# Splitting the late weights on VectorE, two pieces in each of six heads

## The chip, the core and the metric

The kernel runs on one core of one Trainium2 chip. The metric is device time in microseconds (us) of one execution. The core has TensorE (PE, matrix products into the accumulator banks "ps"), VectorE (DVE), ScalarE (ACT), GpSimd (POOL) and SyncE (SP, which issues most DMAs). Each engine takes its own instructions strictly in order and waits on semaphores for the others.

## The reference

One transformer block with adaptive layer norm, for x of shape (2, 2048, 512), 16 heads of 32 columns, and an MLP of width 1024:

```python
ada = silu(c) @ Wada + bada                      # shifts, scales, gates
h = _ln(x) * (1.0 + scale_msa) + shift_msa
q, k, v = h @ Wq + bq, h @ Wk + bk, h @ Wv + bv  # each (2, 2048, 16, 32)
scores = einsum('blhe,bshe->bhls', q, k)
A = softmax(scores / sqrt(32), axis=-1)
out = einsum('bhls,bshd->blhd', A, v)
x = x + gate_msa * (out @ Wo + bo)
h2 = _ln(x) * (1.0 + scale_mlp) + shift_mlp
x = x + gate_mlp * (gelu(h2 @ W1 + b1) @ W2 + b2)
```

Everything is fp32. The kernel gets near fp32 accuracy from TensorE's faster rounded type by splitting each operand into a rounded part ("hi") and the remainder ("lo" = whole minus hi), and adding three products.

## The kernel before, in words

There are three stages. The first (until about 355 us) computes the modulation, the layer norms and q, k, v. The second is attention: 32 pairs of batch and head, called heads 0 to 31 here, one after another. The third, from about 2000 us, is the output projection and the MLP.

**A head of attention** has 16 steps, one for each tile of 128 keys. In a step PE computes four tiles of scores (128 keys by 512 queries) in four parts each (hi times hi, lo times hi, hi times lo, minus the row's maximum: lines 1335, 1337, 1339, 1344), and, in the same step, four tiles of plain scores of the *next* head (line 1323, "max tiles"), from which DVE takes row maxima (line 1059, 128x512 to 128x1). ACT turns each score tile into probabilities (line 849), PE multiplies these by the values (line 1357, four matmuls) and sums the probabilities of 6 of the 16 tiles (line 1348); POOL adds up the other ten (line 693, two additions of 128x1024 a tile).

**Banks.** Scores, max tiles and sums share seven banks. Which tile goes into which bank is a table made ahead of time (`bank_table`, names `USES`). Before PE writes a bank, it waits until the previous content was read (`bank_free`): by ACT for scores ("S"), by DVE for max tiles ("M"), by ACT for sums ("D"). In a step the four max tiles go out in two pairs: rows 2 and 3 near the step's start, rows 0 and 1 in its last part. In most steps one bank serves the first pair's first tile and then the second pair's second tile. At step 5 of head 5 the table has:

```python
"max": [(1, ('S', 340), 419), (6, ('M', 417), 420), (6, ('S', 338), 417), (3, ('M', 415), 418)]
```

Each entry is a bank, what it held before, and the tile's own number; the entries stand for rows 0, 1, 2, 3. DVE reads them in the order 417, 418, 419, 420 (`quad`). So tile 420 (row 1) can't be computed before DVE has read tile 417, the first of the same step.

**The late weights.** Wo and W1 (12 pieces of 128x512) are wanted only in stage three. They are fetched and split during attention through the two halves of a small buffer, `tmp3`. For piece k: SP loads it (`load_late`, at the end of SP's work for a head), ACT writes the rounded part (`split_late_hi`, line 809, after the exponentials of step 11), and POOL writes the remainder (`split_late_lo`, line 698, ahead of its additions of the following head). One piece belongs to each of heads 0 to 11. A half of `tmp3` is loaded again when both parts of the piece before it in that half are done (`late_hi`, `late_lo`). DVE has no work with these pieces before the change.

Of the kernel before, what the change touches and what calls it, by code (L numbers as in the profile page):

```python
# [19 lines left out]
F32 = mybir.dt.float32  # L20
F32R = mybir.dt.float32r
ALU = mybir.AluOpType
# [93 lines left out]
def block_kernel(nc, x, cT, wq, wk, wv, wo, w1, w2, wada, bqT, bkT, b1T, badaT, bada, bv, bo, b2, out):  # L116
# [7 lines left out]
    with ExitStack() as ctx:  # L124
        def sb(name, shape, dt=F32):
            return ctx.enter_context(nc.sbuf_tensor(name, shape, dt))

        def sem(name):
            return ctx.enter_context(nc.semaphore(name))
# [61 lines left out]
        tmp3 = sb("tmp3", [P, 2, D])  # L191
# [52 lines left out]
        late_in = [sem(f"late_in{i}") for i in range(2)]  # L244
        late_hi = sem("late_hi")
        late_lo = sem("late_lo")
# [84 lines left out]
        def rows_of(w, c0):  # L331
# [14 lines left out]
        late = [(wo[k * P:(k + 1) * P, :], [wo_r[:, s, k, :] for s in range(2)]) for k in range(KC)]  # L346
        late += [(w1[k * P:(k + 1) * P, at:at + D], [w1_r[:, s, k, at:at + D] for s in range(2)])
                 for k in range(KC) for at in range(0, FF, D)]
        LATE_STEP = 11
        N_CONST = 5  # L350


# [21 lines left out]
        def _(sp):  # L374
# [110 lines left out]
            def load_hi(g, u):  # L485
                load_q(q_hi[u], qk_hi, g, hi_in[u])
                load_k(k_hi[u], qk_hi, g, hi_in[u])

            def load_v(g, u):
                sp.dma_start(v_sb[u], v_dram[:, g * DH:(g + 1) * DH].rearrange("(t p) d -> p t d", p=P)).then_inc(lo_in[u], 16)  # L490

            def load_lo(g, u):
                load_q(q_lo[u], qk_lo, g, lo_in[u])
                load_k(k_lo[u], qk_lo, g, lo_in[u])
# [15 lines left out]
            def load_sums(g):  # L510

                done = (USES[g + 1][1]["sums"] if g + 1 < G else USES_END)[-1][3]
                for b in range(2):
                    sp.wait_ge(sums_out[b], 16 * sums_before(done + 1, b))
                sp.dma_start(sums_c[:], sums_dram[g * ND:(g + 1) * ND, :].rearrange("n (p x) -> p n x", x=NT)).then_inc(sums_in, 16)
# [3 lines left out]
                sp.wait_ge(rec_ok, g + 1)  # L519
                sp.dma_start(rec_dram[g:g + 1, :].rearrange("o (p x) -> (o p) x", x=NT), rec_c[:]).then_inc(rec_out, 16)  # L520

            def load_late(k):

                if k >= 2:
                    sp.wait_ge(late_hi, k - 1)
                    sp.wait_ge(late_lo, k - 1)
                sp.dma_start(tmp3[:, k % 2, :], late[k][0]).then_inc(late_in[k % 2], 16)

            def head(g):

                sp.wait_ge(b_mm, g * FILLS)
                if g + 2 < G:
                    load_hi(g + 2, (g + 2) % HI_BUF)
                load_sums(g - 1)
                sp.wait_ge(pv_mm, START + g * NT)
                load_lo(g + 1, (g + 1) % TWO)
                load_v(g + 1, (g + 1) % TWO)
                store_rec(g - 1)
                put_max(g + 1, (g + 1) % TWO)
                store_head(g - 1, (g - 1) % TWO)  # L540
                if g + 1 < len(late):
                    load_late(g + 1)


# [19 lines left out]
            load_hi(1, 1)  # L564
            sp.wait_ge(ada_mm, ADA)
            load_late(0)
            sp.wait_ge(qkv_mm, NCHUNK * MM_CHUNK)
            load_v(1, 1)
# [85 lines left out]
        @block.gpsimd  # L654
        def _(pool):
            nc.gpsimd.memset(ident[:], 0.0).then_inc(ident_ok, 1)
            pool.wait_ge(ident_ok, 1)
            nc.gpsimd.affine_select(out=ident[:], in_=ident[:], compare_op=ALU.not_equal, fill=1.0, base=0,
                                    pattern=[[-1, P]], channel_multiplier=1).then_inc(ident_ok, 1)
            nc.gpsimd.memset(minus_half[:], -0.5).then_inc(ident_ok, 1)  # L660
            pool.wait_ge(ident_ok, 3)

            def root(n, wait, added, done):

                pool.wait_ge(wait, (n + 1) * TT)
                nc.gpsimd.tensor_tensor(var_eps[:], var_eps[:], mv[:, :, 1], ALU.add).then_inc(added, 1)  # L666
                pool.wait_ge(added, n + 1)
                nc.gpsimd.tensor_tensor(rstd[:], var_eps[:], minus_half[:], ALU.pow).then_inc(done, 1)

            nc.gpsimd.memset(minus_r[:].bitcast(F32), -1.0).then_inc(minus_ok, 1)  # L670
            pool.wait_ge(minus_ok, 1)
            with pool.Fori(0, NCHUNK) as n:
                root(n, mv_ok, eps_ok, rstd_ok)
            for n in (3, 4):
                _, src, (hi, lo) = w_pieces[n]
                pool.wait_ge(w_hi, n + 1)
                nc.gpsimd.tensor_tensor(lo, src, hi.bitcast(F32), ALU.subtract).then_inc(w2_lo, 1)
            pool.wait_ge(w2_lo, 2)

            def sum_probs(g, between={}):  # L680

                pool.wait_ge(den_mm, START + g)
                for k in range(NADD):
                    t = POOL_TILES[k + 1]
                    if t in between:
                        between[t]()
                    for h in range(HALVES):
                        pool.wait_ge(exp_ok, START + g * FILLS + t * NQ + (h + 1) * NQ // HALVES)
                        at = slice(h * L // HALVES, (h + 1) * L // HALVES)
                        if k:  # L690
                            pool.wait_ge(add_ok, START + (g * NADD + k - 1) * HALVES + h + 1)
                        first = prob[:, POOL_TILES[0] % RING, at] if k == 0 else psum_acc[:, at]
                        nc.gpsimd.tensor_tensor(psum_acc[:, at], first, prob[:, t % RING, at], ALU.add).then_inc(add_ok, 1)  # L693

            def split_late_lo(k):
                pool.wait_ge(late_hi, k + 1)
                hi, lo = late[k][1]
                nc.gpsimd.tensor_tensor(lo, tmp3[:, k % 2, :], hi.bitcast(F32), ALU.subtract).then_inc(late_lo, 1)

            for g in range(G - 1):  # L700
                if 0 < g <= len(late):
                    split_late_lo(g - 1)
                sum_probs(g)
            sum_probs(G - 1, {STEP_ROOT: lambda: root(0, mv3, eps3, rstd3)})

            def normalise(n):

                pool.wait_ge(rec_in, (n + 1) * (16 * KC * NQ))
                pool.wait_ge(oT_in, n * 16 + 32)
                for blk in range(KC):  # L710
                    nc.gpsimd.tensor_tensor(oTf[:, blk, :], oTf[:, blk, :], rec[blk], ALU.mult).then_inc(oT_ok, 1)

            def add_bias(n, b, which, done):
                for t in range(TT):
                    nc.gpsimd.tensor_tensor(xc[b][:, t, :], xc[b][:, t, :], gate_b[:, which, b, :], ALU.add).then_inc(done, 1)  # L715

            def stage3(c, b, nxt):
                n = c * 2 + b
                if nxt:
                    normalise(n + 1)  # L720
                pool.wait_ge(xn3_ok, (n + 1) * TT)
                add_bias(n, b, 1, x1g_ok)
                if nxt:
                    pool.wait_ge(xc_in[1 - b], (c + b) * 16 + 16)
                    add_bias(n + 1, 1 - b, 0, xg_ok)
                    root(n + 1, mv3, eps3, rstd3)

            with pool.Fori(0, CPB - 1) as c:
                for b in range(2):
                    stage3(c, b, True)  # L730
            stage3(CPB - 1, 0, True)
            stage3(CPB - 1, 1, False)
# [3 lines left out]
        def _(act):  # L736
# [70 lines left out]
            def split_late_hi(k):  # L807
                act.wait_ge(late_in[k % 2], 16 * (k // 2 + 1))
                nc.scalar.activation(late[k][1][0], tmp3[:, k % 2, :], ACT.Copy).then_inc(late_hi, 1)
# [44 lines left out]
                        between[t]()  # L854

            def late_pieces(g):
                return {LATE_STEP: lambda: split_late_hi(g)} if g < len(late) else {}

            probs(0, late_pieces(0))
            for i in range(2):  # L860
# [52 lines left out]
        def _(dve):  # L913
# [159 lines left out]
            def head(g, between={}):  # L1073

                q = g * (FILLS // NQ) + (LEAD if g else 0)
                for t, uses in enumerate(USES[g]):
                    if uses["extra"]:
                        quad(uses["extra"], 1 + q // (FILLS // NQ), q % (FILLS // NQ))
                        q += 1
                    if uses["max"][0]:  # L1080
                        quad([uses["max"][r] for r in (2, 3, 0, 1)], 1 + q // (FILLS // NQ), q % (FILLS // NQ))
                        q += 1
                    if t == STEP_RECIP and g:
                        denominators(g - 1)
                    if t in between:
                        between[t]()

            for g in range(G - 1):
                head(g)

            def normalise_first(half):
                dve.wait_ge(oT_in, 16 * half + 16)
# [433 lines left out]
```

## Time and profile before

| | us |
|---|---|
| median of 3 runs | 2467.19 |
| range of the 3 runs | 2467.13 to 2467.81 |
| the profiled execution, own time | 2467.13 |
| its span | 2465.3 |
| PE busy | 2385.3 (97%) |
| DVE busy | 1728.7 (70%) |
| POOL busy | 1517.2 (62%) |
| ACT busy | 1420.6 (58%) |

Busy time is the sum of instruction durations on an engine; matmuls overlap one another, so a busy PE is not one at its peak. The chain of waits, followed back from the last instruction, tells which engine the end of the kernel hangs on. In the row of a group of instructions stand the line and engine, the operation, what it writes and reads, the count, the busy time and the mean of one in ns, and after the bar the time that the engine idled just before these instructions, and who ended it. A timeline row has start and duration in us; several instructions of one kind in a row are merged ("x4"), their duration being from the first start to the last end.

### The profile page before, as it was taken

The numbers are of one execution on the slowest core, as the hardware profiler recorded it, in microseconds if no ns is written. First come the engines' busy times: TensorE is split into PE (matmuls) and PEld (weight loads), VectorE is DVE, ScalarE is ACT, GpSimd is POOL, SyncE is SP. The second block draws the span as 40 slices with busy tenths as digits, with TensorE's granted clock in tenths as the row PEclk, the third lists the DMA queues.
The fourth block names the chain that finished last, engine by engine and source line by source line (L and its number), as shares of the span: only waits on it lengthen the run. The fifth ranks groups of instructions, "written<-read, shape, count | busy, mean of one in ns | idle before, by whom it ended". The sixth has DMA issues, their size and how long they took to land.

```text
span 2465.3 us, 49885 instructions
## 1 busy us (share of the span) xinstructions
PE 2385.3 (97%) x19544; PEld 1349.5 (55%) x19544; DVE 1728.7 (70%) x2866; ACT 1420.6 (58%) x2622; POOL 1517.2 (62%) x718
## 2 busy tenths in 40 slices
PE   6999889999999999999999999999999879999998
PEld 4788663444444444444444444444444448888887
DVE  4444567888888888888788888887887236665653
ACT  3233225777777777777777777777777442222221
POOL 0000106888888888888788878887888443323320
PEclk9999999999999999999999999999999889999999
DMA  8655571422332233323332233223322123222200
GB/s 275 202 180 187 141 184 45 86 59 60 88 83 62 59 85 76 64 55 68 74 75 55 60 77 80 55 59 77 82 55 54 47 60 91 79 68 68 68 35 35
DMA packets 212631, 210.39 MB, mean 85 GB/s; under 512 B 120064, under 2 KB 152832, under 8 KB 203008
## 3 DMA queue, kind: packets, MB, share of 16 engines
q1 hardware_dynamic: 209904, 205.59, 32.2%
q8 instruction: 143, 2.34, 0.4%
q10 hardware_dynamic: 2512, 1.86, 0.3%
q14 instruction: 72, 0.59, 0.1%
HBM read 146.30 MB, written 60.82 MB: 84 GB/s over the span
## 4 chain that ended last, share of the span: by engine, by line
PE 89%; DVE 4%; DMA 3%; ACT 2%; issue 2%; SPq 1%; POOL 0%; ACTq 0%; POOLq 0%
PE ps L1357 20%; PE ps L1226 19%; PE ps L1323 10%; PE ps L1335 10%; PE ps L1348 8%; PE ps L1466 7%; PE ps L1337 6%; PE ps L1339 4%; PE ps L1344 3%; DVE part_max L1059 2%; PE ps L1235 1%; ACT work L827 1%; DMA acts_r<-k_hi 1%; PE ps L1266 1%; DMA work<-in_x 1%
## 5 line engine op out<-in xcount | busy, mean ns | idle before, releaser
L693 POOL TENSOR_TENSOR work<-work 128x1024 f32<-128x1024 f32 x576 | 1350.8, 2405 | 319.3 <-PE ps L1348 203.5
L1059 DVE TENSOR_REDUCE part_max<-ps 128x1 f32<-128x512 f32 x1984 | 1231.4, 682 | 293.0 <-PE ps L1323 293.0
L849 ACT ACTIVATE work<-ps 128x512 f32<-128x512 f32 x2048 | 1057.8, 603 | 339.5 <-PE ps L1344 317.4
L1357 PE MATMUL ps<-work 128*32 128x512 f32 x4096 | 550.4, 610 | 0.1
L1323 PE MATMUL ps<-acts_r 32*128 32x512 f32 x1344 | 417.4, 472 | 3.4 <-DVE part_max L1059 1.1
L1226 PE MATMUL ps<-acts_r,weights_r 128*128 128x512 f32 x1536 | 380.9, 398 | 5.1 <-DVE acts_r L979 3.8
L1226 PEld LDWEIGHTS ps<-acts_r,weights_r 128*128 128x128 f32 x1536 | 291.5, 191 | 70.1 <-issue 6.8
L1335 PEld LDWEIGHTS ps<-acts_r 32*128 32x128 f32 x1408 | 145.2, 184 | 319.9 <-DVE part_max L1059 174.3
L1335 PE MATMUL ps<-acts_r 32*128 32x512 f32 x1408 | 295.1, 468 | 17.1 <-ACT work L849 7.9
L1337 PE MATMUL ps<-acts_r 32*128 32x512 f32 x1408 | 256.0, 394 | 0.0
L1323 PEld LDWEIGHTS ps<-acts_r 32*128 32x128 f32 x1344 | 180.7, 183 | 115.3 <-DVE part_max L1059 99.7
L1348 PE MATMUL ps<-work,ones 128*32 128x512 f32 x1792 | 237.2, 601 | 0.0
L1344 PE MATMUL ps<-acts_r,minus_r 1*128 1x512 f32 x1024 | 228.9, 442 | 0.2 <-DMA acts_r<-max_T 0.2
L1344 PE MATMUL ps<-m_odd,minus_r 1*128 1x512 f32 x1024 | 227.8, 440 | 0.0
L901 ACT ACTIVATE work<-ps,b_sb 128x512 f32<-128x512 f32 x64 | 44.0, 689 | 307.8 <-PE ps L1226 307.8
L1323 PE MATMUL ps<-acts_r,w_r 32*128 32x512 f32 x640 | 199.2, 470 | 1.1
L666 POOL TENSOR_TENSOR var_eps<-var_eps,mv 128x4 f32<-128x4 f32 x16 | 3.2, 200 | 317.4 <-DVE mv L957 317.4
L1226 PE MATMUL ps<-weights_r,acts_r 128*128 128x512 f32 x768 | 186.2, 396 | 12.3 <-DVE acts_r L1102 9.2
L715 POOL TENSOR_TENSOR work<-work,gate_b 128x512 f32<-128x512 f32 x60 | 86.2, 1466 | 170.0 <-DMA work<-in_x 149.6
L1339 PE MATMUL ps<-acts_r 32*128 32x512 f32 x1024 | 184.7, 394 | 0.0
L1466 PE MATMUL ps<-w_r,acts_r 128*128 128x512 f32 x768 | 184.4, 391 | 0.0
L1339 PE MATMUL ps<-w_r,acts_r 32*128 32x512 f32 x1024 | 183.4, 392 | 0.0
(88 smaller groups left out, 2529.0 us busy)
## 6 DMA issues: line engine op xcount, KB each, us to landing
acts_r<-k_hi SPq DMA_DIRECT2D x130, 256.0 KB, 4.7
acts_r<-k_lo SPq DMA_DIRECT2D x129, 256.0 KB, 4.7
work<-in_x SPq DMA_DIRECT2D x16, 1024.0 KB, 5.4
q_hi<-work SPq DMA_DIRECT2D x32, 256.0 KB, 2.6
q_lo<-work SPq DMA_DIRECT2D x32, 256.0 KB, 3.3
k_hi<-work SPq DMA_DIRECT2D x32, 256.0 KB, 2.5
k_lo<-work SPq DMA_DIRECT2D x32, 256.0 KB, 3.2
v_rows<-work SPq DMA_DIRECT2D x32, 256.0 KB, 2.0
```

The source lines that it names most:

```text
L693: nc.gpsimd.tensor_tensor(psum_acc[:, at], first, prob[:, t % RING, at], ALU.add).then_inc(add_ok, 1)
L849: nc.scalar.activation(prob[:, t % RING, j * CH:(j + 1) * CH], ps[:, bank, :], ACT.Exp, scale=SCALE).then_inc(exp_ok, 1)
L1059: nc.vector.tensor_reduce(part_max[:, r * TT + q // NQ, q % NQ:q % NQ + 1], ps[:, bank, :], AX.X, ALU.max).then_inc(a_max, 1)
L1226: mm = nc.tensor.matmul(o, lhs(s, kk), rhs(r, kk), start=(kk == 0 and s == r), stop=(kk == KC - 1 and s == 1))
L1323: nc.tensor.matmul(ps[:, use[0], :], q_hi[u][at, q // NQ * P:(q // NQ + 1) * P], k_hi[u][at, q % NQ * CH:(q % NQ + 1) * CH], start=True, s ...
L1335: nc.tensor.matmul(o, k_hi[u][at, keys], q_hi[u][at, :], start=True, stop=False)
L1337: nc.tensor.matmul(o, k_lo[w][at, keys], q_hi[u][at, :], start=False, stop=False)
L1339: nc.tensor.matmul(o, k_hi[u][at, keys], q_lo[w][at, :], start=False, stop=False)
L1344: nc.tensor.matmul(o, minus_r[row, :], m_row[w][row, :], start=False, stop=True).then_inc(b_mm, 1)
L1348: mm = nc.tensor.matmul(ps[j * DH:(j + 1) * DH, bank, :], ones[:, 0:DH], src(j), start=True, stop=True)
L1357: mm = nc.tensor.matmul(ps[j * DH:(j + 1) * DH, O_BANK, :], v_sb[g % TWO][:, t, :], prob[:, t % RING, j * CH:(j + 1) * CH], start=(t == 0) ...
L1466: mm = nc.tensor.matmul(ps[:, 4 + t, :], g_r[:, f % 4, s, t * P:(t + 1) * P], w2_r[:, r, f, :], start=(f == 0 and s == r), stop=(f == FB - ...
```

## The change

The 12 pieces are handled two to a head in heads 0 to 5 instead of one to a head in heads 0 to 11. ACT writes the rounded part of one piece after step 4 and of the other after step 11. The remainder moves from POOL to DVE, right behind the maxima of the same steps 4 and 11. SP loads two pieces at a time.

```diff
-        LATE_STEP = 11
+        LATE_STEPS = (4, 11)
+        LATE_HEADS = len(late) // len(LATE_STEPS)
...
-            def load_late(k):
-
-                if k >= 2:
-                    sp.wait_ge(late_hi, k - 1)
-                    sp.wait_ge(late_lo, k - 1)
-                sp.dma_start(tmp3[:, k % 2, :], late[k][0]).then_inc(late_in[k % 2], 16)
+            def load_late(g):
+
+                for k in range(g * len(LATE_STEPS), (g + 1) * len(LATE_STEPS)):
+                    if k >= 2:
+                        sp.wait_ge(late_hi, k - 1)
+                        sp.wait_ge(late_lo, k - 1)
+                    sp.dma_start(tmp3[:, k % 2, :], late[k][0]).then_inc(late_in[k % 2], 16)
...
-                if g + 1 < len(late):
+                if g + 1 < LATE_HEADS:
                     load_late(g + 1)
...
-            def split_late_lo(k):
-                pool.wait_ge(late_hi, k + 1)
-                hi, lo = late[k][1]
-                nc.gpsimd.tensor_tensor(lo, tmp3[:, k % 2, :], hi.bitcast(F32), ALU.subtract).then_inc(late_lo, 1)
-
             for g in range(G - 1):
-                if 0 < g <= len(late):
-                    split_late_lo(g - 1)
                 sum_probs(g)
...
             def late_pieces(g):
-                return {LATE_STEP: lambda: split_late_hi(g)} if g < len(late) else {}
+                first = g * len(LATE_STEPS)
+                return {t: lambda k=first + i: split_late_hi(k) for i, t in enumerate(LATE_STEPS) if g < LATE_HEADS}
...
+            def split_late_lo(k):
+                dve.wait_ge(late_hi, k + 1)
+                hi, lo = late[k][1]
+                nc.vector.tensor_tensor(lo, tmp3[:, k % 2, :], hi.bitcast(F32), ALU.subtract).then_inc(late_lo, 1)
+
+
             for g in range(G - 1):
-                head(g)
+                first = g * len(LATE_STEPS)
+                head(g, {t: lambda k=first + i: split_late_lo(k) for i, t in enumerate(LATE_STEPS) if g < LATE_HEADS})
```

On DVE, head 1 before the change reads as follows (part_max is a row maximum of one tile, row_max and max_T finish the next head's maxima, den_c and rec_c are the softmax denominators):

```order
L1059 TENSOR_REDUCE part_max<-ps 128x1 [waits a_mm] x48
L1069 TENSOR_REDUCE den_c<-sums_c 128x16 [waits sums_in]
L1071 RECIPROCAL rec_c<-den_c 128x16 [waits den_ok]
L1059 TENSOR_REDUCE part_max<-ps 128x1 [waits a_mm] x16
L1005 TENSOR_REDUCE row_max<-part_max 128x16 [waits maxT_ok,a_max]
```

The same place on DVE after the change, where L1087 is the remainder of a late piece (weights_r from tmp3) and L1055 is what was L1059:

```order
L1055 TENSOR_REDUCE part_max<-ps 128x1 [waits a_mm] x32
L1087 TENSOR_TENSOR weights_r<-tmp,weights_r 128x512 [waits late_hi]
L1055 TENSOR_REDUCE part_max<-ps 128x1 [waits a_mm] x16
L1065 TENSOR_REDUCE den_c<-sums_c 128x16 [waits sums_in]
L1067 RECIPROCAL rec_c<-den_c 128x16 [waits den_ok]
L1055 TENSOR_REDUCE part_max<-ps 128x1 [waits a_mm] x12
L1087 TENSOR_TENSOR weights_r<-tmp,weights_r 128x512 [waits late_hi]
L1055 TENSOR_REDUCE part_max<-ps 128x1 [waits a_mm] x4
L1001 TENSOR_REDUCE row_max<-part_max 128x16 [waits maxT_ok,a_max]
```

The 64 maxima between two row_max are the same; two instructions that wait for ACT's `late_hi` now stand among them. On POOL before the change, from the last instructions of stage one (w_r is W2's remainder) through heads 0 and 1 to the start of head 2 (eighteen additions a head):

```order
L677 TENSOR_TENSOR w_r<-work,w_r 128x2048
L677 TENSOR_TENSOR w_r<-work,w_r 128x1536
L693 TENSOR_TENSOR work<-work 128x1024 x18
L698 TENSOR_TENSOR weights_r<-tmp,weights_r 128x512
L693 TENSOR_TENSOR work<-work 128x1024 x18
L698 TENSOR_TENSOR weights_r<-tmp,weights_r 128x512
```

The same stretch of POOL after the change (L695 is what was L693), to its last addition in head 31, where two small instructions of a layer norm stand between additions:

```order
L679 TENSOR_TENSOR w_r<-work,w_r 128x2048
L679 TENSOR_TENSOR w_r<-work,w_r 128x1536
L695 TENSOR_TENSOR work<-work 128x1024 x570
L668 TENSOR_TENSOR var_eps<-var_eps,mv 128x4
L670 TENSOR_TENSOR rstd<-var_eps,minus_half 128x4
L695 TENSOR_TENSOR work<-work 128x1024 x6
```

The twelve remainders are gone from POOL; nothing else moved on it.

## Rows read from the trace of the kernel before

**Rows 1.** The chain that ended last: shares of the span by engine.

```profile
PE 89%; DVE 4%; DMA 3%; ACT 2%; issue 2%; SPq 1%; POOL 0%; ACTq 0%; POOLq 0%
```

**Rows 2.** Attention heads 5 and 13 by ACT's exponentials: stretch, length, ACT busy, clock, DMA.

```profile
623.11:672.85 49.74, 33.06 (x65) 1.00 0.32 74
1020.99:1070.71 49.72, 33.05 (x65) 1.00 0.31 68
```

**Rows 3.** The page's costliest groups: POOL's additions and DVE's maxima.

```profile
L693 POOL TENSOR_TENSOR work<-work 128x1024 f32<-128x1024 f32 x576 | 1350.8, 2405 | 319.3 <-PE ps L1348 203.5
L1059 DVE TENSOR_REDUCE part_max<-ps 128x1 f32<-128x512 f32 x1984 | 1231.4, 682 | 293.0 <-PE ps L1323 293.0
```

**Rows 4.** Timeline of PE's weight loads (PEld), head 5, late in step 5.

```profile
639.21 0.18 PEld L1323 LDWEIGHTS ps<-acts_r 32*128 32x128 f32 x1 [0.31 <-DVE part_max L1059]
```

**Rows 5.** Timeline of DVE in head 5: the four maxima of steps 5 and 12.

```profile
638.46 2.48 DVE L1059 TENSOR_REDUCE part_max<-ps 128x1 f32<-128x512 f32 x4 [0.23 <-PE ps L1323]
659.39 2.48 DVE L1059 TENSOR_REDUCE part_max<-ps 128x1 f32<-128x512 f32 x4 [0.23 <-PE ps L1323]
```

**Rows 6.** Timeline of ACT in head 5: steps 4, 5 and 11.

```profile
636.57 2.06 ACT L849 ACTIVATE work<-ps 128x512 f32<-128x512 f32 x4 [0.64 <-POOL work L693]
639.22 2.07 ACT L849 ACTIVATE work<-ps 128x512 f32<-128x512 f32 x4 [0.59 <-PE ps L1344]
659.37 0.65 ACT L809 ACTIVATE weights_r<-tmp 128x512 fp32r<-128x512 f32 x1
```

**Rows 7.** Timeline of POOL in head 5, around steps 4 and 11.

```profile
636.41 4.72 POOL L693 TENSOR_TENSOR work<-work 128x1024 f32<-128x1024 f32 x2
657.43 4.73 POOL L693 TENSOR_TENSOR work<-work 128x1024 f32<-128x1024 f32 x2
```

**Rows 8.** Timeline of POOL, heads 4 to 5: the remainder.

```profile
621.71 1.35 POOL L698 TENSOR_TENSOR weights_r<-tmp,weights_r 128x512 fp32r<-128x512 f32 x1
629.08 2.38 POOL L693 TENSOR_TENSOR work<-work 128x1024 f32<-128x1024 f32 x1 [6.03 <-PE ps L1348]
```

**Rows 9.** DVE's subtraction of the same form and size in stage one.

```profile
L979 DVE TENSOR_TENSOR acts_r<-work,acts_r x64: 691/692/694, 23.4 to 2410.5; 128x512 fp32r<-128x512 f32 x64
```

**Rows 10.** Head 31: DVE's two-input instructions beside POOL's additions.

```profile
1936.95 4.51 DVE L1096 TENSOR_TENSOR tmp<-tmp,acts_r 128x512 f32<-128x512 f32 x2 [3.75 <-DMA tmp<-attention_T]
1942.16 2.06 DVE L1102 TENSOR_TENSOR acts_r<-tmp,acts_r 128x512 fp32r<-128x512 f32 x1 [0.70 <-ACT acts_r L869]
1942.16 2.66 DVE L1102 TENSOR_TENSOR acts_r<-tmp,acts_r 128x512 fp32r<-128x512 f32 x2 [0.70 <-ACT acts_r L869]
1940.87 2.80 POOL L693 TENSOR_TENSOR work<-work 128x1024 f32<-128x1024 f32 x1
```

**Rows 11.** Head 0: timelines of DVE and POOL around steps 5 and 12.

```profile
379.61 2.48 DVE L1059 TENSOR_REDUCE part_max<-ps 128x1 f32<-128x512 f32 x4 [0.43 <-PE ps L1323]
406.71 3.08 DVE L1059 TENSOR_REDUCE part_max<-ps 128x1 f32<-128x512 f32 x5 [0.22 <-PE ps L1323]
379.10 2.39 POOL L693 TENSOR_TENSOR work<-work 128x1024 f32<-128x1024 f32 x1 [1.43 <-ACT work L849]
403.28 4.70 POOL L693 TENSOR_TENSOR work<-work 128x1024 f32<-128x1024 f32 x2 [0.93 <-ACT work L849]
```

**Rows 12.** Stretches: all engines' busy time, TensorE's granted clock, DMA.

```profile
core 0: us, PE busy (x) PEld busy (x) DVE busy (x) ACT busy (x) POOL busy (x), PEclk, DMA share, GB/s
377.93:389.13 11.20, 10.73 (x99) 4.55 (x96) 9.53 (x17) 6.80 (x14) 7.58 (x4) 1.00 0.01 2
389.13:402.12 12.99, 12.49 (x100) 5.00 (x99) 9.93 (x17) 6.90 (x14) 10.96 (x5) 0.87 0.00 1
393.40:396.83 3.43, 2.95 (x20) 1.36 (x16) 3.21 (x7) 0.79 (x2) 2.23 (x1) 1.00 0.00 0
396.83:400.24 3.41, 3.39 (x20) 0.89 (x20) 1.85 (x3) 1.83 (x4) 2.58 (x2) 0.50 0.00 0
1943.10:1949.80 6.70, 6.62 (x32) 2.81 (x32) 2.23 (x4) 3.55 (x8) 3.25 (x3) 0.50 0.02 4
```

## The prediction

> **What bounds the kernel now.** I read the views in this order. The chain of waits first: the end of the kernel hangs on PE for 89% of the span, and on POOL for 0% [rows 1]. Then attention by stretches: head 5, which carries a late piece, takes 49.74 us, and head 13, which carries none, takes 49.72 us [rows 2]. So the late work costs nothing where it stands today: there is nothing in it to win back. Then the timelines of one head, to see how tightly the engines are tied together at the two places where something is put in. The reader is to look at idle times and at who ended them. Late in step 5 of head 5 a weight load of PE starts at 639.21, after 0.31 us of waiting for a maximum of DVE [rows 4]. DVE's four maxima of that step start at 638.46 and take 2.48 us [rows 5], and the mean of one is 682 ns [rows 3]; so the first ends at about 639.14, 0.07 us before PE's load. This is the bank rule shown in the code: tile 420 needs the bank that DVE frees by reading tile 417 of the same step. DVE itself had idled only 0.23 us before its four maxima. PE waits for DVE and DVE waits for PE within the same step, so there is no store of finished work between them: what comes late on DVE ahead of a step's first maximum comes late on PE by the same amount. PE has nothing else to do meanwhile, as its instructions are in order, and it can't catch up later, since it is the engine on the chain.
>
> **The change, part by part.**
>
> *POOL's remainder goes.* Twelve instructions of 1.35 us each go from the head of POOL's work for a head. After each POOL idles 6.03 us until PE's sum of the head before is done [rows 8]. The gain is 0: the wait for PE ends last, with or without it. At the upper end, if all were on the path, 12 x 1.35 = 16 us.
>
> *ACT's rounded part at step 4.* One piece is in place at step 11 today: 0.65 us at 659.37, the start of it already within the end of the last exponential [rows 6]. At step 4 the exponentials end at 638.63 (636.57 + 2.06) and the next start at 639.22 after 0.59 us of idling; a piece there runs from 638.49 to 639.14 and fits. In heads 6 to 11 a piece of 0.65 us at step 11 goes, which costs nothing now (head 5 against head 13 above). Cost 0; if the cover were gone, 6 x 0.65 = 4 us.
>
> *SP's loads.* The count stays 12. They are issued after the other DMAs of a head, so that nothing is queued behind them but the next head's work, whose first wait is for PE. The second load of a pair needs the piece of step 11 to be done, and SP comes there only after the maxima of step 12. Cost 0.
>
> *DVE's remainder, a new wait.* This decides. The instruction stands behind the maxima of step 4 (and 11) and waits for `late_hi`, hence for ACT to finish the four exponentials of that step and the rounded part. Queued behind it on DVE are the maxima of step 5 (and 12), and PE waits for the first of these at once. Alone, such a subtraction takes 0.69 us [rows 9]. But it reads two operands in SBUF, and beside POOL's additions that is another matter. In head 31 the one at 1942.16 took 2.06 us; POOL's addition ran from 1940.87 to 1943.67, and the subtraction ended at 1944.22, 0.55 us after it. The two before ended at 1941.46 (1936.95 + 4.51), again 0.55 us after an addition that ended at 1940.91 [rows 10] (its end is the start 1940.87 of the next, plus the 0.04 to 0.05 us by which they overlap). So DVE's two-input instruction waits for POOL's running addition to end, then runs, and the next instruction of DVE starts 0.08 us before its end (the pair ends 2.66 us after 1942.16, its second took 0.68, so it started at 1944.14), which is POOL's end + 0.47 us. POOL's addition behind it is stretched (2.80 us against a mean of 2405 ns [rows 3]), and so it does get its turn between additions that stand back to back.
>
> The Trainium skill ("SBUF — State Buffer", section "SBUF: two separate sides") describes this as a lock on a pair of ports shared by VectorE and GpSimd, held for the whole instruction, and names instructions with two SBUF inputs; the trace agrees, with 2.06 us for 0.69 us of work.
>
> Now step 4 of head 5. ACT's rounded part ends at 639.14. POOL runs two additions from 636.41 to 641.13, the second from about 638.74 [rows 7]. The subtraction is asked for in the midst of the second, waits for 641.13, and the maxima of step 5 start at 641.13 + 0.47 = 641.60, where they start at 638.46 today: 3.14 us late. Step 11: rounded part until 660.02; POOL's pair from 657.43 to 662.16, the second from 659.77; the maxima of step 12 start at 662.63 instead of 659.39: 3.24 us late. Heads 1 to 5 repeat this within 0.1 us, so 5 x (3.14 + 3.24) = 31.9 us. Head 0 has more tiles and another phase: at step 4 POOL's addition ends at 381.49 (379.10 + 2.39), the next maxima start at 379.61 today: 381.96 - 379.61 = 2.35. At step 11 it ends at 407.98 (403.28 + 4.70) and the maxima start at 406.71: 1.74 us [rows 11]. Together 4.1 us. Sum of direct stalls: 36.0 us. Below, without any effect of POOL, DVE would restart 0.6 us after ACT's end, at 639.80 and 660.68: 1.34 and 1.29 us, 16 us in all with head 0. Above, with a request just after an addition has begun, 2.39 + 0.6 us more than the exponentials' end, near 3.6 us each, 43 us. I take 36.0, as it comes from the very phases of this trace.
>
> *TensorE's clock.* In head 0 the granted clock falls without any long gap: from 393.40 to 396.83 PE was busy 2.95 of 3.43 us with 20 matmuls (waiting for maxima), and from 396.83 to 400.24 the clock was 0.50, that is 1.2 GHz instead of 2.4. The steps around it took 12.99 us, where three like them at full clock took 11.20: 1.79 us lost [rows 12]. Attention's matmuls are small, and a stall of 3.1 us is deeper than the one that sufficed there. So I charge each of the 12 stalls one such stretch: 12 x 1.79 = 21.5 us. From below 0, if PE keeps its clock. From above, a stretch like the 6.70 us at 0.50 in head 31 [rows 12] costs about half of itself, 3.4 us, or 40 us in all.
>
> **Sum.** 36.0 + 21.5 = 57.5 us on the profiled execution's 2467.13 us (span 2465.3 and 1.8 around it), which is 0.06 us under the median of the three runs, 2467.19: 2524.6. One us goes off, because after the first stall of a head POOL, gated by delayed exponentials, is a little ahead of its present phase at step 11. I say 2524.
>
> **The rivals.**
>
> *Long throttling.* As forecast, but the clock stays low for longer, 3.4 us of loss or more a stall. 36 + 40 = 76: 2543. For it: the row of head 31 [rows 12]. Against it: there PE had little to do anyway, and head 0 recovered each time after 3.4 us.
>
> *Stalls without throttling.* 36 us alone: 2503. For it: in head 0 the maxima also compete in extra tiles, which heads 1 to 5 don't have. Against it: a whole stall of 3.1 us is more than 0.5 us of idling.
>
> *No wait for POOL.* DVE gets in beside POOL: 16 us, 2483 (with throttling in part of the stalls up to 2500). Against it: all of [rows 10].
>
> *The banks hide it (the other side: not slower).* With seven banks PE could run on while DVE waits; this decides from a store of 3.2 us of freed banks. Then the time is 2467. Against it: the 0.07 us between DVE's first maximum and PE's load [rows 4, 5], in each step of this kind.
>
> *POOL is relieved.* The remainder takes 1.35 us on POOL and 0.69 on DVE alone [rows 8, 9]. If POOL's time counted, 12 x (1.35 - 0.69) = 8 us would be won: 2459. The Trainium skill ("GPSIMD Engine Reference", section "4.1 Engine selection") gives elementwise work to VectorE, GpSimd being about half as fast with two inputs. Against it: the 6.03 us in which POOL then waits for PE.
>
> **Chances.** Forecast 0.56, long throttling 0.11, no throttling 0.17, no wait for POOL 0.08, banks 0.05, POOL relieved 0.03. The measurement tells 0.2% (about 5 us) from no change. Faster 0.03, same 0.05, slower 0.92. The forecast's own range is 2512 to 2540 (each stall's loss by the clock between 0.8 and 3.1 us). The range of 8 in 10 takes in no throttling and most of long throttling, and begins where the case without POOL does: 2484 to 2550.
>
> **What would show it.** In the new profile heads 1 to 5 take about 59.5 us each instead of 49.74, heads 6 to 12 still 49.73. The twelve subtractions on DVE show a mean near 2.4 us (asked for at 639.2, ended at 641.68), not 0.69, and end 0.55 us behind an addition of POOL. PE has 12 gaps near 3 us that end with a maximum, and stretches at 0.50 behind them. Wrong would be: head lengths of 49.7 (banks); subtractions of 0.69 us (no wait for POOL); heads 1 to 5 at 56 us at a clock of 1.00 throughout (no throttling).

## The result, and the profile after

| | before | after |
|---|---|---|
| median | 2467.5 us (4 runs, 2467.13 to 2470.48) | 2526.44 us (4 runs, 2525.95 to 2527.97) |
| ratio, 95% interval | | 1.0238, 1.022 to 1.0255 |
| profiled execution, span | 2467.13, 2465.3 | 2520.45, 2518.7 |

The changed kernel is 2.4% slower. The forecast was 2524.

The chain of waits of the kernel after, shares by engine, stands against [rows 1]:

```profile
PE 86%; DVE 4%; ACT 3%; DMA 2%; issue 2%; POOL 1%; SPq 1%; ACTq 0%; POOLq 0%
```

PE is still what the end hangs on, with 3 points less; ACT and POOL have 1 more each, for POOL the first. Heads as stretches (against [rows 2]; stretch, length, busy time and count of PE, PEld, DVE, ACT, POOL, then the granted clock, DMA share and GB/s): heads 1, 2, 5, 6, and one stretch inside head 1:

```profile
core 0: us, PE busy (x) PEld busy (x) DVE busy (x) ACT busy (x) POOL busy (x), PEclk, DMA share, GB/s
429.63:487.82 58.19, 52.71 (x507) 23.26 (x507) 44.94 (x71) 38.87 (x75) 43.16 (x18) 0.94 0.28 67
487.81:549.02 61.21, 53.36 (x508) 23.53 (x507) 47.33 (x71) 38.87 (x75) 42.65 (x18) 0.92 0.27 62
668.58:726.79 58.21, 52.72 (x508) 23.22 (x507) 44.99 (x71) 38.87 (x74) 43.16 (x18) 0.94 0.26 58
726.79:776.50 49.71, 49.59 (x508) 22.33 (x507) 40.58 (x69) 37.63 (x72) 42.20 (x18) 1.00 0.30 67
450.36:453.78 3.42, 3.42 (x28) 1.91 (x31) 2.62 (x5) 1.61 (x5) 0.41 (x1) 0.50 0.00 0
```

The loss sits in the heads with late pieces and nowhere else: head 6 starts at 726.79 instead of 672.85 us, 53.9 us later, and the whole span is 53.4 us longer. Heads 1, 3 and 5 take 58.2 to 58.3 us, heads 2 and 4 take 61.2; head 6 has its 49.7 again. Head 0 takes 75.9 instead of 69.3 us. As attention happens to begin 1.2 us earlier in this trace (353.78 against 354.97), heads 0 to 5 together are 55.1 us longer. The last row is a stretch at 1.2 GHz, one of ten in heads 1 to 5, where the kernel before had none.

Step 5 of head 1, timelines of DVE, ACT, POOL and PE (start, duration, what, idle before and who ended it), against [rows 4 to 7]:

```profile
445.63 2.47 DVE L1087 TENSOR_TENSOR weights_r<-tmp,weights_r 128x512 fp32r<-128x512 f32 x1 [0.96 <-ACT weights_r L804]
448.02 1.28 DVE L1055 TENSOR_REDUCE part_max<-ps 128x1 f32<-128x512 f32 x2
444.94 0.65 ACT L804 ACTIVATE weights_r<-tmp 128x512 fp32r<-128x512 f32 x1
442.85 7.46 POOL L695 TENSOR_TENSOR work<-work 128x1024 f32<-128x1024 f32 x3
448.75 0.50 PE L1326 MATMUL ps<-acts_r,w_r 32*128 32x512 f32 x1 [2.97 <-DVE part_max L1055]
```

This is the forecast's picture: DVE idles 0.96 us for ACT's part, its subtraction takes 2.47 us, the maxima behind it start at 448.02, and PE, which before had such a wait of 0.31 us on its weight loads alone, stands still for 2.97 us. All twelve:

```profile
L1087 DVE TENSOR_TENSOR weights_r<-tmp,weights_r x12: 1470/2463/4344, 379.0 to 709.8; 128x512 fp32r<-128x512 f32 x12
```

The durations are given in ns as least/median/most: the median is 2.46 us, the longest 4.34. The two longest are in heads 2 and 4. DVE and POOL in head 2, step 11:

```profile
525.64 2.48 DVE L1055 TENSOR_REDUCE part_max<-ps 128x1 f32<-128x512 f32 x4 [0.24 <-PE ps L1326]
529.02 4.34 DVE L1087 TENSOR_TENSOR weights_r<-tmp,weights_r 128x512 fp32r<-128x512 f32 x1 [0.90 <-ACT weights_r L804]
533.29 2.47 DVE L1055 TENSOR_REDUCE part_max<-ps 128x1 f32<-128x512 f32 x4
525.82 7.00 POOL L695 TENSOR_TENSOR work<-work 128x1024 f32<-128x1024 f32 x3
536.05 2.35 POOL L695 TENSOR_TENSOR work<-work 128x1024 f32<-128x1024 f32 x1 [3.23 <-ACT work L844]
```

Here POOL makes not one but two additions (it is in the midst of the second of the three at 529.02, and goes on to the end of the third at 532.82) before DVE comes in; the subtraction ends 0.55 us after that. By then POOL has run out of probabilities and idles 3.23 us until ACT delivers.

### The profile page after: what moved, and what is told of

Its sections match the earlier page's. It is cut to its first block, busy times and chain, and to the rows that moved or that the text cites. A ratio compares the mean times of both kernels' runs of the same rounds, so it can differ in the third digit from the quotient of the medians.

```text
span 2518.7 us, 49885 instructions
## 1 busy us (share of the span) xinstructions
PE 2405.8 (96%) x19544; PEld 1356.3 (54%) x19544; DVE 1757.6 (70%) x2878; ACT 1421.9 (56%) x2622; POOL 1506.6 (60%) x706
## 4 chain that ended last, share of the span: by engine, by line
PE 86%; DVE 4%; ACT 3%; DMA 2%; issue 2%; POOL 1%; SPq 1%; ACTq 0%; POOLq 0%
PE ps L1360 19%; PE ps L1229 19%; PE ps L1326 10%; PE ps L1338 9%; PE ps L1351 8%; PE ps L1469 7%; PE ps L1340 6%; PE ps L1342 4%; PE ps L1347 3%; ACT work L844 1%; DVE weights_r L1087 1%; DVE part_max L1055 1%; POOL work L695 1%; PE ps L1238 1%; ACT work L822 1%
## 5 line engine op out<-in xcount | busy, mean ns | idle before, releaser
L695 POOL TENSOR_TENSOR work<-work 128x1024 f32<-128x1024 f32 x576 | 1355.1, 2409 | 384.7 <-PE ps L1351 227.2
L1055 DVE TENSOR_REDUCE part_max<-ps 128x1 f32<-128x512 f32 x1984 | 1232.1, 682 | 306.6 <-PE ps L1326 306.6
L1360 PE MATMUL ps<-work 128*32 128x512 f32 x4096 | 556.8, 616 | 0.2 <-ACT work L844 0.2
L1326 PE MATMUL ps<-acts_r 32*128 32x512 f32 x1344 | 420.5, 478 | 26.1 <-DVE part_max L1055 23.9
L1338 PE MATMUL ps<-acts_r 32*128 32x512 f32 x1408 | 299.5, 474 | 16.5 <-ACT work L844 7.9
L1340 PE MATMUL ps<-acts_r 32*128 32x512 f32 x1408 | 259.3, 398 | 0.0
L1342 PE MATMUL ps<-acts_r 32*128 32x512 f32 x1024 | 186.3, 397 | 0.0
```

What stands on the lines that cost most here:

```text
L1055: nc.vector.tensor_reduce(part_max[:, r * TT + q // NQ, q % NQ:q % NQ + 1], ps[:, bank, :], AX.X, ALU.max).then_inc(a_max, 1)
L1326: nc.tensor.matmul(ps[:, use[0], :], q_hi[u][at, q // NQ * P:(q // NQ + 1) * P], k_hi[u][at, q % NQ * CH:(q % NQ + 1) * CH], start=True, s ...
L1338: nc.tensor.matmul(o, k_hi[u][at, keys], q_hi[u][at, :], start=True, stop=False)
L1340: nc.tensor.matmul(o, k_lo[w][at, keys], q_hi[u][at, :], start=False, stop=False)
L1342: nc.tensor.matmul(o, k_hi[u][at, keys], q_lo[w][at, :], start=False, stop=False)
L1360: mm = nc.tensor.matmul(ps[j * DH:(j + 1) * DH, O_BANK, :], v_sb[g % TWO][:, t, :], prob[:, t % RING, j * CH:(j + 1) * CH], start=(t == 0) ...
```

## The experiments

All are changes of the kernel after. Times of before are from runs on the same chip.

**e1: the remainder back on POOL.** Same schedule, same pairs.

```diff
-                nc.vector.tensor_tensor(lo, tmp3[:, k % 2, :], hi.bitcast(F32), ALU.subtract).then_inc(late_lo, 1)
+                nc.gpsimd.tensor_tensor(lo, tmp3[:, k % 2, :], hi.bitcast(F32), ALU.subtract).then_inc(late_lo, 1)
...
+                sum_probs(g, {t: lambda k=first + i: split_late_lo(k) for i, t in enumerate((6, 13)) if g < LATE_HEADS})
...
```

> As the changed kernel (two pieces a head in heads 0 to 5, ACT's rounded part after steps 4 and 11, loads in pairs), but the remainder is back on POOL, between its additions, ahead of those for tiles 6 and 13. Theory (the loss is all from DVE's waiting instruction): heads 1 to 5 take 49.7 us again, since POOL has 6 us of idling in a head and the two remainders take 2.7 us; time 2467, within 2 us. Rival (the denser schedule itself costs: ACT's part at step 4, or the paired loads): some of the 59 us stays, heads 1 to 5 at 51 us or more.

Measured: 2466.89 us (10 runs) against 2466.18 (13 runs), ratio 1.0001 (0.9992 to 1.0011). Head 5:

```profile
623.71:673.45 49.74, 49.63 (x508) 22.34 (x507) 40.64 (x69) 38.65 (x74) 44.64 (x21) 1.00 0.30 70
```

ACT's part at step 4 and the paired loads are free, and POOL carries two remainders a head (x21 in this row: two remainders, the head's 18 additions and one more that the edge of the stretch cuts) at no cost. The whole loss comes with DVE's instruction and its waits.

**e2: one SBUF input instead of two.** The late remainders stay unwritten here.

```diff
-                nc.vector.tensor_tensor(lo, tmp3[:, k % 2, :], hi.bitcast(F32), ALU.subtract).then_inc(late_lo, 1)
+                nc.vector.tensor_reduce(spare[:], tmp3[:, k % 2, :], AX.X, ALU.max).then_inc(late_lo, 1)
```

> As the changed kernel, but in place of the subtraction DVE takes a maximum over the same 128x512 piece in SBUF (one SBUF input, 128x1 out, same wait for ACT's part), which leaves the late remainders unwritten. Theory (DVE's two-input instruction waits for POOL's addition): the instruction takes 0.68 us in all 12 places, the next maxima are 1.3 us late each time instead of 3.1, direct stalls 16 us; with the clock falling behind some of them the time is 2484 to 2500, heads 1 to 5 at 52.3 to 55.5 us. Rival (the wait for ACT is the whole of it, and POOL's additions only happen to end then): the instruction again takes 2 us or more, time near 2520.

Measured: 2488.9 us against 2466.18, ratio 1.009 (1.0074 to 1.0107). The twelve instructions, and heads 2 and 3:

```profile
L1088 DVE TENSOR_REDUCE spare<-tmp x12: 685/686/689, 381.8 to 681.8; 128x1 f32<-128x512 f32 x12
482.88:535.18 52.30, 49.92 (x508) 22.21 (x507) 41.80 (x71) 38.86 (x74) 42.14 (x18) 1.00 0.32 74
535.18:589.27 54.09, 51.69 (x508) 22.37 (x507) 41.80 (x71) 38.87 (x74) 42.17 (x18) 0.97 0.31 70
```

The same place, the same length of work, an addition of POOL running at each of the twelve, and it takes 0.69 us each time. e2 changes the output too (128x1 instead of 128x512), so one could put the wait down to writing to SBUF. Against that stands DVE's reciprocal, in the kernel after, with one input in SBUF and its output there, if a small one; 30 of the 32 begin while an addition of POOL runs:

```profile
L1067 DVE RECIPROCAL rec_c<-den_c x32: 252/253/255, 461.0 to 2065.3; 128x16 f32<-128x16 f32 x32
```

None of them waits. So the wait for POOL goes with the second SBUF input; a one-input instruction with an output of 128x512 in SBUF wasn't run. What is left is the wait for ACT and the work: 52.30 - 49.73 = 2.57 us in a head, 1.29 a piece, which is the lower bound worked out in the prediction (1.34 and 1.29). Head 3 is 1.79 us longer than head 2 with the same work; it holds one stretch at 0.50, from 575.37 to 578.78, and head 2 none. That is the price of one such stretch, the same 1.79 as in [rows 12]; head 4, with one too, takes 54.2.

**e3: one step later**, behind the maxima of steps 5 and 12, where ACT's part has long been made.

```diff
-                head(g, {t: lambda k=first + i: split_late_lo(k) for i, t in enumerate(LATE_STEPS) if g < LATE_HEADS})
+                head(g, {t + 1: lambda k=first + i: split_late_lo(k) for i, t in enumerate(LATE_STEPS) if g < LATE_HEADS})
```

> As the changed kernel, but DVE's subtraction stands one step later (behind the maxima of steps 5 and 12), where ACT's part is long done, so that only the wait for POOL is left. By the phases of the trace of before: at step 5 it is asked for at 640.9, POOL's addition ends at 641.13, maxima of step 6 start at 641.60 instead of 641.19: 0.4 us late; at step 12 it is asked for at 662.3, POOL's addition ends at 664.50, next maxima at 664.97 instead of 662.96: 2.0 us late. Theory: 2.4 us of direct stalls a head, heads 1 to 5 at 52 to 54 us, time 2480 to 2492. Where POOL takes two additions in a row, 2.3 us more at that place. Rival (the loss is the wait for ACT): heads at 49.7 to 50.5, time under 2472.

Measured: 2513.37 us (2500.15 to 2515.87) against 2466.18, ratio 1.0173 (1.0143 to 1.0203): slower than both theories said. Step 5 went as expected (0.79 to 0.83 us each in heads 1 to 5, next maxima 0.4 us late). Step 12 did not; DVE and POOL in head 1:

```profile
466.80 0.21 DVE L1007 STREAM_TRANSPOSE max_T<-row_max 128x32 f32<-128x32 f32 x1
466.94 7.35 DVE L1087 TENSOR_TENSOR weights_r<-tmp,weights_r 128x512 fp32r<-128x512 f32 x1
474.21 2.47 DVE L1055 TENSOR_REDUCE part_max<-ps 128x1 f32<-128x512 f32 x4
462.10 11.63 POOL L695 TENSOR_TENSOR work<-work 128x1024 f32<-128x1024 f32 x5
476.96 2.36 POOL L695 TENSOR_TENSOR work<-work 128x1024 f32<-128x1024 f32 x1 [3.23 <-ACT work L844]
```

Asked for at 466.94, just after an addition had begun, the subtraction waited for three of them and ended 0.55 us behind the last (462.10 + 11.63 = 473.73, then 474.29): 7.35 us for 0.69 us of work, alike in all of heads 1 to 5. It came in when POOL had nothing left to add, because ACT had no scores, because PE waited for DVE. A direct wait for ACT had no part in it. My expectation that DVE loses no more than the running addition, or one more, was wrong.

**e4 and e5: in POOL's idle time.** DVE's subtractions stand behind the maxima of steps 0 and 1 of the following head. In e5 ACT's parts come at steps 8 and 11 instead of 4 and 11.

```diff
-                first = g * len(LATE_STEPS)
-                head(g, {t: lambda k=first + i: split_late_lo(k) for i, t in enumerate(LATE_STEPS) if g < LATE_HEADS})
+                first = (g - 1) * len(LATE_STEPS)
+                head(g, {t: lambda k=first + i: split_late_lo(k) for i, t in enumerate((0, 1)) if 0 < g <= LATE_HEADS})
...
                 load_v(g + 1, (g + 1) % TWO)
+                if g < LATE_HEADS:
+                    load_late(g)
...
```

> As the changed kernel, but DVE's two subtractions stand behind the maxima of steps 0 and 1 of the following head, where POOL idles 6 us waiting for PE's sum, and where DVE itself idles 1.1 us before the next maxima; loads of a head's two pieces follow them. Same 12 instructions on DVE. Theory: each takes 0.69 us, hidden in DVE's idle 1.1 us; heads 1 to 6 take 49.7 us, time 2467, within 2 us. Rival (DVE has no room for 12 more instructions, wherever they stand): at least 0.6 us a piece, 2474 or more.

Measured: 2503.47 us against 2466.18, ratio 1.015 (1.0133 to 1.0167), which fits the rival's words, but not for its reason. DVE's instructions (first row) and ACT in head 1 (second row):

```profile
L1086 DVE TENSOR_TENSOR weights_r<-tmp,weights_r x12: 680/682/683, 426.2 to 711.8; 128x512 fp32r<-128x512 f32 x12
445.48 0.63 ACT L803 ACTIVATE weights_r<-tmp 128x512 fp32r<-128x512 f32 x1 [5.33 <-DMA tmp<-in_wo]
```

The subtractions cost 0.68 us each and hid; the maxima behind them waited for PE as always. But the loads could now be issued only at 439.4, step 4 wanted the data at once, and ACT stood 5.33 us before it, as it did for 4.2 to 5.3 us in each of heads 1 to 5, with a half-clock stretch of 6.8 us in each. I had made a new wait of my own. e5 moves only ACT's step:

> As e4 (DVE's subtractions behind the maxima of steps 0 and 1 of the following head, in POOL's idle time), but ACT's rounded parts after steps 8 and 11, so that the two loads, which e4 issued near step 3, have landed. Theory (in e4 the subtractions were free, 0.68 us each and no later maxima, and its whole loss was ACT waiting up to 5.3 us for a load at step 4): heads 1 to 6 take 49.7 us, time 2467, within 2 us. Rival (12 more instructions on DVE cost something wherever they stand): 2474 or more.

Measured: 2467.08 us (10 runs) against 2466.62 (13 runs), ratio 1.0002 (0.9992 to 1.0011). The twelve instructions and head 5:

```profile
L1086 DVE TENSOR_TENSOR weights_r<-tmp,weights_r x12: 681/682/683, 425.2 to 677.5; 128x512 fp32r<-128x512 f32 x12
622.56:672.32 49.76, 49.65 (x508) 22.35 (x507) 41.83 (x71) 38.66 (x74) 42.18 (x18) 1.00 0.31 77
```

Twelve more instructions on DVE, pieces still in pairs, are free where POOL idles and DVE has 1.1 us to spare. So not the load of DVE, but the place, makes the 59 us.

**e6 and e10: PE kept busy during the stall.** Before PE comes to the tile that waits for DVE, it computes eight matmuls into the bank of the tile before, which is free and is overwritten by the true result. In e6 they are copies of the true tile (32 rows), in e10 they use all 128 rows. Shown is e10's form; `copies` is 8 for the first tile of the second pair in steps 5 and 12 of heads 0 to 5, and 0 elsewhere.

```diff
...
+                for _ in range(copies):
+                    nc.tensor.matmul(ps[:, use[0], :], w2_r[:, 0, 0, 0:P], w2_r[:, 0, 1, :], start=True, stop=True)
                 nc.tensor.matmul(ps[:, use[0], :], q_hi[u][at, q // NQ * P:(q // NQ + 1) * P],
...
```

> As the changed kernel, but in steps 5 and 12 of heads 0 to 5 the first max tile of the second pair is computed eight times more into its own, already free bank, before PE comes to the tile that waits for DVE. These 96 matmuls (about 0.22 us each) keep PE busy for 1.8 us of a 2.4 to 3 us stall and delay nothing. Theory (a stall costs its own length and, beside it, a half-clock stretch that follows): the stalls stay, but the granted clock stays at 1.00 behind most of them; heads 1, 3, 5 at 55.5 us instead of 58.2, time 2505 to 2515, faster than the changed kernel with more work. Rival (the clock stretches are not what the remaining 16 us are, or PE's filler has to be paid): 2526 or more.

> As e6, but the eight filling matmuls of a stall use all 128 rows of the array (W2's rounded part, 128x128 by 128x512, into the same free bank, overwritten by the true max tile) instead of 32 rows. In e6 the matmuls filled the stalls in the records (gaps of 1.2 us instead of 3.0 at step 5) and yet the clock fell as before. Theory (the clock follows how much of the array works, not whether a matmul runs): no half-clock stretch behind the stalls of step 5, and fewer behind those of step 12; heads with single turns of POOL at 55.5 us, time 2508 to 2520. Rival (the clock follows something else in the stall, such as the waiting itself): stretches as in e6, time 2526 or more.

Measured: e6 2531.22 us against 2466.62, ratio 1.0262 (1.0245 to 1.0279); e10 2517.76 us (2510.7 to 2520.45) against 2468.84, ratio 1.0188 (1.0171 to 1.0205). e6, the time that holds the stall of step 5 of head 1, and what followed:

```profile
450.00:453.40 3.40, 2.27 (x15) 1.47 (x9) 3.11 (x3) 1.34 (x3) 3.40 (x2) 1.00 0.82 125
454.64:458.05 3.41, 3.41 (x28) 1.81 (x28) 2.29 (x4) 1.28 (x3) 0.39 (x1) 0.50 0.02 5
```

e10, the same two places, and the whole of heads 1 and 4:

```profile
445.00:448.40 3.40, 2.77 (x14) 1.80 (x12) 3.36 (x3) 1.09 (x3) 3.40 (x2) 1.00 0.81 123
449.40:452.80 3.40, 3.40 (x40) 1.53 (x36) 3.04 (x5) 2.32 (x5) 1.07 (x2) 1.00 0.02 5
429.03:484.75 55.72, 54.57 (x523) 25.19 (x523) 45.21 (x71) 38.85 (x74) 43.19 (x18) 1.00 0.31 70
604.99:663.09 58.10, 54.80 (x524) 25.20 (x523) 47.34 (x71) 38.75 (x74) 42.75 (x18) 1.00 0.28 67
```

In e6 PE's gap at step 5 was down from 2.97 to 1.18 us and the clock fell to 0.50 all the same, in every head from 1 to 5: the expectation was wrong, the filling bought nothing. Its heads with single turns of POOL, 3 and 4, take 58.3 and 58.5 us, like heads 1, 3 and 5 of the kernel after, and the other three take 61.2 to 61.4. In e10 the gap was 0.63 us and no stretch at 0.50 followed step 5 in any of these heads; head 1 has a clock of 1.00 throughout and takes 55.72 us, against 58.19 in the kernel after. Its direct stalls are 3.16 + 2.93 us, and 49.73 + 6.09 = 55.8: nothing but the stalls is left. Head 4 has a second turn of POOL and yet a clock of 1.00 throughout: its stalls are 3.16 and 5.24 us, and 49.73 + 8.40 = 58.1, as measured. So the 2.5 us between head 1 here and in the kernel after are the clock's. The two fillings differ in rows and also in how much of the stall they cover (0.63 against 1.18 us of gap left), so that their difference isn't put down to rows alone.

**e7: steps 6 and 9**, ACT's parts at steps 4 and 8.

```diff
-        LATE_STEPS = (4, 11)
+        LATE_STEPS = (4, 8)
...
+                head(g, {t: lambda k=first + i: split_late_lo(k) for i, t in enumerate((6, 9)) if g < LATE_HEADS})
```

> As the changed kernel, but ACT's parts after steps 4 and 8 and DVE's subtractions behind the maxima of steps 6 and 9, steps in which PE has sums to make and DVE idles 1.1 us. By the trace of before they are asked for 0.2 and 0.05 us after an addition of POOL has begun (643.41, 652.75). Theory A (who asks that early after a start loses the next turns too, as at step 12 of e3, until POOL has no more probabilities to add): stalls of 4 to 7 us each, heads 1 to 5 over 60 us, time 2525 to 2560. Theory B (DVE gets its turn at the end of the running addition, e3's step 12 was special because POOL was near its end of work): 1.5 and 1.7 us a piece, heads at 53 to 56 us, time 2487 to 2500.

Measured: 2483.49 us (2480.07 to 2487.0) against 2466.62, ratio 1.0063 (1.0046 to 1.0079). The twelve, and heads 3 and 5:

```profile
L1087 DVE TENSOR_TENSOR weights_r<-tmp,weights_r x12: 1971/2440/2805, 387.8 to 670.3; 128x512 fp32r<-128x512 f32 x12
531.02:583.24 52.22, 49.90 (x508) 22.18 (x507) 45.30 (x71) 38.87 (x75) 43.16 (x18) 1.00 0.31 73
638.07:691.53 53.46, 50.99 (x508) 22.73 (x507) 45.75 (x71) 38.87 (x74) 43.15 (x18) 0.97 0.27 63
```

Theory B holds, if a little too dear (2487 to 2500 expected), and theory A falls: though asked for as little as 0.13 us after an addition's start, no subtraction here waited for a second one. They are as long as in the kernel after (median 2.44), but DVE has 1.1 us to spare at these steps, and nothing waits for ACT; PE's gaps are 0.9 to 1.4 us, and in heads 1 and 3 the clock stays at 1.00.

**e8: two instructions of half the size.**

```diff
+                nc.vector.tensor_tensor(lo[:, :half], tmp3[:, k % 2, :half], hi[:, :half].bitcast(F32), ALU.subtract)
+                nc.vector.tensor_tensor(lo[:, half:], tmp3[:, k % 2, half:], hi[:, half:].bitcast(F32), ALU.subtract).then_inc(late_lo, 1)
```

> As the changed kernel, but the subtraction on DVE is made in two instructions of 128x256 each, one behind the other, the same work in all. Theory (each two-input instruction has to wait for its own turn between POOL's additions): the second half waits for one more addition, 2.4 us more a piece where POOL has work ready: heads 1 to 5 at 62 to 66 us, time 2545 to 2565. Rival (once DVE is in, what stands behind it follows at once): 0.06 us more a piece, 2527.

Measured: 2552.39 us against 2466.62, ratio 1.0344 (1.0327 to 1.0361). DVE in head 1, step 4:

```profile
451.06 2.19 DVE L1088 TENSOR_TENSOR weights_r<-tmp,weights_r 128x256 fp32r<-128x256 f32 x1 [0.95 <-ACT weights_r L804]
453.18 2.56 DVE L1089 TENSOR_TENSOR weights_r<-tmp,weights_r 128x256 fp32r<-128x256 f32 x1
```

As expected: the second half doesn't follow the first at once, it waits for another addition of POOL. The wait is paid by the instruction and not by the amount of work, at these two sizes.

**e9: one piece a head**, `LATE_STEPS = (11,)`, heads 0 to 11.

> As the changed kernel, but one piece a head in heads 0 to 11, at step 11, as before the change; only DVE makes the remainder. Theory (the loss is paid a piece, by DVE's instruction, and doesn't come from two pieces in one head): each of heads 1 to 11 takes 49.73 + 3.2 (direct stall at step 11) + 1.4 (clock) = 54.3 us, more where POOL takes a second turn (about 57), time 2515 to 2540. Rival (it is the crowding of two pieces into a head): heads under 51 us, time under 2485.

Measured: 2555.04 us against 2468.84, ratio 1.035 (1.0332 to 1.0367): above the range. The twelve, and head 4:

```profile
L1087 DVE TENSOR_TENSOR weights_r<-tmp,weights_r x12: 1784/4923/4959, 405.4 to 1037.6; 128x512 fp32r<-128x512 f32 x12
597.87:655.72 57.85, 52.40 (x508) 23.08 (x507) 45.54 (x70) 38.24 (x74) 42.16 (x18) 0.91 0.29 65
```

The loss is indeed paid a piece and not by crowding. But each piece from head 1 on waited for the running addition and one more (4.9 us), which made it dearer than in pairs; the expectation had priced the single turn.

## Why the prediction came out, step by step

*Nothing to win back: held.* POOL's remainder, ACT's part at step 4 and SP's loads at nothing are shown together by e1 (ratio 1.0001).

*No store between DVE and PE: held.* Each lateness of DVE shows as a gap of PE; e2 gives it with a plain 0.69 us instruction: in its head 2 the maxima are 1.34 and 1.26 us late, 2.60 together, and the head is 2.57 us longer. (For this case the prediction writes that DVE restarts 0.6 us after ACT's end; its figures use 0.66.)

*DVE waits for POOL's running addition: held at step 4.* The maxima of step 5 start 3.12 us late in heads 1 to 5 (in head 1 at 448.02, where 444.67, the end of the maximum before, + 0.23 was due), forecast 3.14. e2 (one input: no wait), e5 (POOL idle: no wait) and e8 (two instructions: two waits) show the mechanism.

*The same at step 11: this term missed in its parts.* The forecast had one addition and 3.24 us in each head. Measured were 2.6 us in heads 1, 3 and 5, as POOL, ahead by its phase, ended its addition sooner, and 4.9 and 5.0 in heads 2 and 4, where POOL took a second turn. Heads 1 to 5 have 17.7 us, forecast 16.2. That POOL can go twice or three times was in none of my cases; the sum came out near because the two deviations offset each other, which was luck. With every piece at a second turn, as in e9, it would have been missed.

*Sum of direct stalls:* 15.6 + 17.7 in heads 1 to 5, 4.5 in head 0, together 37.8 us, forecast 36.0.

*Clock: right in kind, mis-sized.* 12 x 1.79 = 21.5 us were charged. The 55.1 us of heads 0 to 5 less 37.8 leave 17.3, 1.4 a stall; in heads 1 to 5 it is 48.5 - 33.3 = 15.2 us, 1.5 a stall. e2 confirms 1.79 for a stretch that PE meets with work to do, and e10 shows that without the stretches only the stalls remain. Why a stall costs less than a whole such stretch is not resolved: in each of heads 1, 3 and 5 there are two of 3.4 us, for 2.6 to 2.9 us.

*What the rivals are worth now.* Banks and POOL's relief are gone (the loss, e1). No wait for POOL is what e2 brings about, 2489 where 2483 was worked out without the clock. Stalls without throttling is e10's heads 1 and 4. Long throttling asked for 3.4 us or more a stall; it was 1.4.

*The 6 us between the profiled 2520.45 and the median 2526.44.* The forecast was worked out on the profiled execution: 57.5 us less one, where 53.3 were measured between the two profiled executions and 58.9 between the medians. So the closeness of 2524 to the median is in part luck, a clock term that was too dear against 6 us that the profile doesn't hold. The trace has two second turns. A few more in the timed runs would do it (2.3 us each and the clock); e3's spread of 16 us points the same way. This is argued, as a timed run leaves no trace.

*Still open: who gets the turn.* Of 42 subtractions (or first halves) that were asked for during additions of tiles 4, 6 and 9, none had to let POOL take a second addition first. Of 36 asked for during tiles 10 and 12 in heads 1 and later, 25 did (2 of 5 in the kernel after, 5 of 5 in e3, 3 of 5 in e6, 0 of 5 in e8, 11 of 11 in e9, 4 of 5 in e10). The time since the addition's start doesn't decide it (e7), nor do pairs (e9). What the 25 have in common is that DVE came in only when POOL had nothing ready: POOL's next addition followed after 2.9 to 3.2 us of idling. The other 11 came in at the end of the running addition. I have no cause.

## What to carry to other kernels

Before work is moved from GpSimd to VectorE because it is faster there, ask two things of the trace: whether the place it leaves was waited for (here POOL idled 6 us behind it), and what stands in line behind it at the new place. A VectorE instruction with two SBUF inputs among back-to-back GpSimd additions cost here at least what was left of the running addition, at times two or three of them, and a second such instruction behind it cost that again (e8). At moments when GpSimd idled and VectorE had slack the same twelve were free (e5). And a wait placed in an engine that feeds the bottleneck step by step was paid in full (e2), with what the clock took behind it.

## What the runs showed of the hardware

DVE's 128x512 subtraction of 0.69 us took up to 7.4 us beside POOL's additions, three of which ran before it (e3): the order is not one turn each. In heads 1 to 5 a half-clock stretch of PE followed a gap of 2.4 to 4.8 us each time (kernel after), one of 0.9 to 1.4 us in 6 of 20 places (e2 and e7), and a stall of 2.97 us filled by eight 32-row matmuls to a gap of 1.18 us still every time at step 5 (e6), but filled by eight 128-row matmuls to a gap of 0.63 us never (e10). With the same filling, gaps of 2.6 to 2.7 us at step 12 came with such a stretch in heads 2, 3 and 5 and not in head 4 (e10).
